# Two transformer layers on eight cores: ScalarE adds every feed-forward bias, one subtraction moves ahead of the first denominators, and TensorE runs more dummy columns ahead of the first scores

## The chip, the cores and the metric

The kernel runs on the eight NeuronCores of one Trainium2 chip. Each core computes one of the eight batch rows on its own; the cores exchange nothing. The metric is the device time of one execution in microseconds, and it is that of the slowest core.

## The reference, cut to what matters

For each batch row, x is 128 tokens by 128 features and the context 120 tokens by 128 features. Four residual or final steps follow one another:

```python
x = x + xattn0(ctx, ctx, layernorm(x))        # 16 heads of 8, softmax(q k / sqrt(128)) v, then Wo
x = x + moe(layernorm(x))                     # 2 shared + 16 routed experts of width 64, top 4, gelu
x = x + xattn1(layernorm(x), ctx, mask)       # one head, masked softmax
h = layernorm(x)
q, k, v = fff_q(h), fff_k(h), fff_v(h)        # three "fast feed-forward" networks
x = x + softmax(q @ k.T / sqrt(128)) @ v

def fff(h):                                   # a tree of 15 nodes picks one of 16 leaves for each token
    sel = one_hot(leaf(h))
    hidden = relu(h @ w1[leaf] + b1[leaf])    # computed here for all 16 leaves of width 64
    return (hidden * sel) @ w2 + sel @ b2
```

Everything is float32. The part the change touches most is `hidden * sel`: for three networks it is 3 x 16 x 64 = 3072 hidden rows by 128 tokens.

## The kernel before, in words

The whole row sits in SBUF; each tile is at most 128 partitions wide. There are no loops over tiles of the input: the program is one hand-written sequence for each engine, and the order on an engine is the order of the text. Engines wait for one another by semaphores (`wait_ge`, `then_inc`). All weights are fetched by ten DMAs at the start; nine of them from the SyncE queue and that of x from ScalarE's.

**The start (lines 540 to 560).** TensorE first runs dummies: `warm(count, width)` (L534) multiplies a zero tile by a zero tile into a PSUM bank that nobody reads. One has `width` columns, 512 unless stated. Between the dummies stand the few matmuls that lead to the first scores: the fold of the query and key weights (L546), the transposition of the centred x (L551), the spread of rstd over the partitions (L554), the query matmul (L557). VectorE scales the queries (L408), and the scores (L563, four heads' groups in rows of 32) and transposed scores (L568) follow.

**The first attention (lines 571 to 630).** The sixteen heads are handled in four parts p. VectorE takes the negated maximum of part p (L388, on semaphore `s_nm`). TensorE adds it to the transposed scores by a matmul with a 16-bit identity: `less_max(p)` (L575), four matmuls. ScalarE then takes the exponential of part p (L313, `s_p`). TensorE adds up denominators with `denominators(p)` and values with `values(p)`; both are `attend` (L582), eight float32 matmuls each, and wait for the exponential of their part. VectorE takes the reciprocal once the last denominators are there (`s_den`), and TensorE goes on with L632.

**The last feed-forward (lines 707 to 784).** The 3072 hidden rows are 24 chunks of 128, in six groups g of four chunks (512 columns of one PSUM bank). Network `4 * g // 8` owns group g: groups 0 and 1 are q, 2 and 3 are k, 4 and 5 are v. Groups 0 and 1 are computed from the not yet normalised x (L710) and are later multiplied by rstd on VectorE (`scale_raw`, L496, `s_scaled`); the others come normalised from `ffn_up(g)` (L735, `s_fup`). `taken` (L501) is the choice of leaves, as 0 or 1. For each group two things are due: bias and relu, and the product with `taken`. Before the change they are shared out so:

```python
BY_DVE = (0, 3, 5)   # VectorE: add of the bias (L507), then max(.,0) * taken (L511)
BY_ACT = (2, 1, 4)   # ScalarE: Relu with bias, a pass for each chunk (L355); GpSimd: the product (L296)
```

The tiles `biased` and `hid` are separate for each group. `ffn_down(g)` (L750) then adds the group into its network's accumulator with eight matmuls, in the order 0, 1, 2, 3, first half of 4. With a network complete, its result is copied out: q by ScalarE (L363), k by VectorE (`kT`, L520), v by VectorE (L526). The self scores (L776) need q and k; between the steps of that last softmax TensorE runs the rest of groups 4 and 5. L530 adds everything up on VectorE, and the output DMA follows.

`read(g)` (L723) is the wait that keeps `ffn_up(4)` and `ffn_up(5)` from overwriting the banks of groups 0 and 1: for both it is a wait for `s_scaled`.

## Time and profile before

| | us |
|---|---|
| median of 3 runs (lowest, highest) | 47.44 (47.44, 47.59) |
| the profiled execution | 47.43 |
| its span on the slowest core (core 3) | 45.4 |
| spans of cores 0 to 7 | 44.0, 45.3, 43.2, 45.4, 43.9, 43.6, 43.0, 44.1 |
| busy on core 3: TensorE, VectorE, ScalarE, GpSimd | 39.0, 24.3, 18.0, 16.4 |

The profile is one execution. A span runs from a core's first to its last instruction; the execution's time also has what lies around it. Unless a core is named, rows are those of the slowest core. In a timeline, neighbouring instructions of one line are merged: the second figure reaches from the first one's start to the last one's end, and in square brackets stands the engine's idle time ahead of them with what ended it. Matmuls are pipelined, so one ends some 0.2 to 0.3 us after it starts while the next starts earlier; the distance from start to start tells the pace.

### The profile page before, as it was taken

The page shows a single profiled execution, that of the slowest core. Times are in us where ns is not written, and L with a number is a line of the kernel's source. Part 1 is how long each engine was busy: PE and PEld are TensorE (multiplying, and loading weights), DVE is VectorE, ACT ScalarE, POOL GpSimd, SP SyncE. Part 2 cuts the span into 40 slices and gives each one's busy share as a digit, 9 for nine tenths or more (in the row PEclk, how much of TensorE's full clock was granted, in tenths as well). Part 3 has the DMA queues.
Part 4 walks back from the last instruction along what each step waited for, and adds up shares of the span by engine and source line. Part 5 has one row for each costly group of instructions (what it writes and reads, how often), then busy time and mean ns, then how long its engine had stood idle before and what let it go on. Part 6 is the DMA issues. An engine that isn't in the chain of part 4 may idle for free.

```text
span 45.4 us, 903 instructions; the slowest of 8 cores (43.0 to 45.4 us)
## 1 busy us (share of the span) xinstructions
PE 39.0 (86%) x327; PEld 29.3 (65%) x327; DVE 24.3 (54%) x65; ACT 18.0 (40%) x51; POOL 16.4 (36%) x44
## 2 busy tenths in 40 slices
PE   1999999997999988999999699999992699999400
PEld 1226642976678756999924199788990699987200
DVE  0025120799807346729755565376999998221320
ACT  0949400008560744999942520007696002015000
POOL 4995182000195039892531003500569920000000
PEclk9999999999999999999999999999999999999995
DMA  0222998799999998998300000000000000000001
GB/s 0 64 60 57 198 248 202 157 319 299 307 373 313 314 339 249 325 346 303 130 11 0 0 14 0 7 0 0 0 0 0 0 0 0 0 0 0 0 0 57
DMA packets 1503, 5.33 MB, mean 117 GB/s; under 512 B 175, under 2 KB 860, under 8 KB 1244
## 3 DMA queue, kind: packets, MB, share of 16 engines
q1 hardware_dynamic: 1356, 5.21, 38.6%
q10 hardware_dynamic: 144, 0.08, 0.6%
q8 instruction: 2, 0.03, 0.3%
q14 instruction: 1, 0.01, 0.1%
HBM read 5.22 MB, written 0.07 MB: 116 GB/s over the span
## 4 chain that ended last, share of the span: by engine, by line
PE 72%; DVE 13%; issue 5%; ACT 3%; DVEq 0%
PE bank L750 12%; PE bank L537 8%; PE bank L582 5%; PE bank L661 5%; PE bank L676 5%; PE bank L563 4%; PE bank L710 4%; PE bank L568 4%; DVE biased L507 4%; DVE hid L511 3%; PE bank L575 3%; PE bank L735 2%; PE bank L546 2%; PE bank L557 1%; ACT probT L313 1%
## 5 line engine op out<-in xcount | busy, mean ns | idle before, releaser
L537 PE MATMUL bank<-zero 128*128 128x512 f16 (+3 forms) x18 | 6.4, 458 | 1.0 <-DVE zero L392 1.0
L296 POOL TENSOR_TENSOR hid<-biased,taken 128x512 f32<-128x512 f32 x3 | 3.9, 1307 | 3.6 <-ACT biased L355 3.6
L750 PE MATMUL bank<-hid,w_sb 128*128 128x128 f32 x32 | 3.8, 278 | 1.3 <-DVE hid L511 1.3
L750 PEld LDWEIGHTS bank<-hid,w_sb 128*128 128x128 f32 x32 | 3.6, 192 | 1.5 <-DVE hid L511 1.5
L313 ACT ACTIVATE probT<-bank 120x512 f32<-120x512 f32 x4 | 2.3, 597 | 5.5 <-PE bank L575 5.4
L222 POOL TENSOR_TENSOR rstd<-ve,minushalf 128x1 f32<-128x1 f32 x3 | 1.7, 568 | 7.5 <-DVE ve L376 7.5
L735 PE MATMUL bank<-x3nT,w_sb 128*128 128x128 f32 x32 | 4.3, 283 | 0.0
L735 PEld LDWEIGHTS bank<-x3nT,w_sb 128*128 128x128 f32 x32 | 3.8, 191 | 0.3 <-issue 0.2
L355 ACT ACTIVATE biased<-bank,pc 128x128 f32<-128x128 f32 x8 | 2.3, 362 | 3.9 <-PE bank L735 3.9
L537 PEld LDWEIGHTS bank<-zero 128*128 128x128 f16 x18 | 2.2, 127 | 2.4 <-issue 1.1
L388 DVE TENSOR_REDUCE negmax<-bank 128x4 bf16<-128x480 f32 x4 | 2.4, 649 | 2.1 <-PE bank L563 2.1
L511 DVE SCALAR_TENSOR_TENSOR hid<-biased,taken 128x512 f32<-128x512 f32 x3 | 3.2, 1059 | 0.1
L661 PE MATMUL bank<-x1nT,up_sb 128*128 128x128 f32 x18 | 2.4, 279 | 0.2 <-DVE x1nT L384 0.2
L568 PEld LDWEIGHTS bank<-qT,keys_by 32*120 32x120 f32 x32 | 2.0, 319 | 0.9 <-issue 0.9
L661 PEld LDWEIGHTS bank<-x1nT,up_sb 128*128 128x128 f32 x18 | 2.2, 191 | 0.4 <-issue 0.4
L266 POOL TENSOR_TENSOR downc<-down_sb,downc 128x768 f32<-128x768 f32 (+1 forms) x2 | 2.3, 1158 | 0.1
L750 PE MATMUL bank<-w_sb,hid 128*128 128x128 f32 x16 | 2.3, 275 | 0.0
L710 PE MATMUL bank<-x3cT,w_sb 128*128 128x128 f32 x16 | 2.2, 281 | 0.0
L263 POOL TENSOR_SCALAR downc<-dsum 128x9 f32<-128x9 f32 x1 | 0.3, 279 | 5.2 <-DVE dsum L415 5.2
L710 PEld LDWEIGHTS bank<-x3cT,w_sb 128*128 128x128 f32 x16 | 2.0, 194 | 0.1
L676 PE MATMUL bank<-downc,gated 128*128 128x129 f32 x16 | 2.0, 280 | 0.0
L563 PE MATMUL bank<-keys_by,qT 32*128 32x480 f32 x8 | 2.0, 1083 | 0.1
(185 smaller groups left out, 80.1 us busy)
## 6 DMA issues: line engine op xcount, KB each, us to landing
w_sb<-in_w SPq DMA_DIRECT2D x2, 1536.0 KB, 14.6
down_sb<-in_down SPq DMA_DIRECT2D x1, 576.0 KB, 6.1
up_sb<-in_up SPq DMA_DIRECT2D x1, 576.0 KB, 9.5
pc<-in_packc SPq DMA_DIRECT2D x1, 318.0 KB, 7.1
pv<-in_packv SPq DMA_DIRECT2D x1, 192.0 KB, 2.7
leafb_sb<-in_leafb SPq DMA_DIRECT2D x1, 192.0 KB, 9.5
xw<-in_x ACTq DMA_DIRECT2D x1, 74.0 KB, 2.3
ctxT_sb<-in_ctxT SPq DMA_DIRECT2D x1, 64.0 KB, 2.1
```

The costliest lines, as they stand in the source:

```text
L296: pool.tensor_tensor(hid[:, 4 * g:4 * g + 4, :], biased[:, 4 * g:4 * g + 4, :], taken_of(g), ALU.mult).then_inc(s_hp, 1)
L313: act.activation(probT[:, p, :], SCT[p][0:S2, :], ACT.Exp, scale=SCALE).then_inc(s_p, 1)
L388: dve.tensor_reduce(negmax[:, p, :], SC[p][:, 0:GROUPS * S2].rearrange("t (j k) -> t j k", k=S2), AX.X, ALU.max, negate=True).then_inc(s_n ...
L511: dve.scalar_tensor_tensor(hid[:, 4 * g:4 * g + 4, :], biased[:, 4 * g:4 * g + 4, :], 0.0, taken_of(g), ALU.max, ALU.mult).then_inc(s_hv, 1)
L537: pe.matmul(where[:, 0:width], zero[:, :].broadcast_to([128, 128]), zero[:, :].broadcast_to([128, width]), start=True, stop=True)
L563: pe.matmul(SC[p][:, 0:GROUPS * S2], qT0[32 * p:32 * p + 32, :], keys_by[32 * p:32 * p + 32, :, :].rearrange("d j k -> d (j k)"), start=Tr ...
L568: pe.matmul(SCT[p][0:S2, j * T:(j + 1) * T], keys_by[32 * p:32 * p + 32, j, :], qT0[32 * p:32 * p + 32, :], start=(j == 0), stop=False, ti ...
L661: last = pe.matmul(UP[i][:, (c - c0) * T:(c - c0 + 1) * T], up0_sb[:, c * 128:(c + 1) * 128], src[:, :], start=True, stop=True)
L676: return pe.matmul(Y1[:, 0:DM], src[:, c, :], downc[:, c, :], start=first, stop=last)
L710: done = pe.matmul(FUP[c // 4][:, c % 4 * T:(c % 4 + 1) * T], w1_sb[:, c * 128:(c + 1) * 128], xcT[3][:, :], start=True, stop=True)
L735: last = pe.matmul(FUP[g % 4][:, i * T:(i + 1) * T], w1_sb[:, c * 128:(c + 1) * 128], xnT[3][:, :], start=True, stop=True)
L750: return pe.matmul(FACC[net][:, 0:128], *((w, act) if net < 2 else (act, w)), start=start, stop=stop)
```

## The change

Three edits are made together.

1. Ahead of the first scores the dummies become 6 x 512 at the start, 256 after the fold, 512 after the transposition, 512 after the spread of rstd (a new one), 512 after the query matmul: 4864 columns in place of 3584.
2. In the first attention TensorE's order becomes subtraction 0, 1, 2, denominators 0, subtraction 3, denominators 1, values 0, denominators 2, values 1, denominators 3, values 2, values 3.
3. In the last feed-forward ScalarE adds the bias and takes relu for all six groups, in the order 2, 0, 1, 3, 4, 5. GpSimd takes the products of groups 2 and 3, VectorE those of 0, 1, 4 and 5 with a plain tensor_tensor. `ffn_down` runs in the order 2, 0, 1, 3, first half of 4. The wait in `ffn_up` is written out as `s_scaled`, as it was in effect.

```diff
--- before.py
+++ after.py
@@ -31,8 +31,9 @@
 GATE_AT = 2
 NETS, LEAVES, NODES, DEPTH = 3, 16, 15, 4
 CH = 8
-BY_DVE = (0, 3, 5)
-BY_ACT = (2, 1, 4)
+BIASED = (2, 0, 1, 3, 4, 5)
+BY_POOL = (2, 3)
+BY_DVE = (0, 1, 4, 5)
 RAW = 2
 PARTS = 3
 EPS = 1e-5
@@ -175,8 +176,8 @@
         s_leaf, s_nd, s_right, s_cnt, s_taken = (
             sem("leaf_step"), sem("node_scores"), sem("node_right"), sem("leaf_counts"), sem("leaves_taken"))
         s_rb3, s_raw, s_scaled = sem("rstd3_taken"), sem("raw_up"), sem("raw_scaled")
-        s_fup, s_ba, s_bv, s_hp, s_hv, s_net, s_q, s_k, s_v = (
-            sem("ffn_up"), sem("biased_act"), sem("biased_dve"), sem("hidden_pool"), sem("hidden_dve"), sem("net_out"), sem("q_taken"), sem("k_taken"), sem("v_taken"))
+        s_fup, s_ba, s_hp, s_hv, s_net, s_q, s_k, s_v = (
+            sem("ffn_up"), sem("biased"), sem("hidden_pool"), sem("hidden_dve"), sem("net_out"), sem("q_taken"), sem("k_taken"), sem("v_taken"))
         s_ss, s_sm, s_se, s_sr, s_spT, s_sT2, s_so, s_x3f, s_out = (
             sem("self_scores"), sem("self_max"), sem("self_exp"), sem("self_reciprocal"), sem("self_pT_psum"), sem("self_pT"),
             sem("self_out"), sem("x3_full"), sem("out_ready"))
@@ -291,8 +292,8 @@
             pool.tensor_scalar(x3full[:, :], xc[3][:, 0:D], xc[3][:, D:DM], p1rec[:, :], ALU.add, ALU.mult).then_inc(s_x3f, 1)
 
             pool.wait_ge(s_taken, 1)
-            for i, g in enumerate(BY_ACT):
-                pool.wait_ge(s_ba, i + 1)
+            for g in BY_POOL:
+                pool.wait_ge(s_ba, BIASED.index(g) + 1)
                 pool.tensor_tensor(hid[:, 4 * g:4 * g + 4, :], biased[:, 4 * g:4 * g + 4, :], taken_of(g), ALU.mult).then_inc(s_hp, 1)
 
         @block.scalar
@@ -356,7 +357,7 @@
                                           bias=pc[:, C_B1 + k:C_B1 + k + 1])
                 last.then_inc(s_ba, 1)
 
-            for g in BY_ACT:
+            for g in BIASED:
                 bias_relu(g)
 
             act.wait_ge(s_net, 1)
@@ -502,20 +503,10 @@
                               ALU.is_ge).then_inc(s_taken, 1)
             scale_raw(1)
 
-            def hidden(g, src):
-
-                dve.tensor_tensor(biased[:, 4 * g:4 * g + 4, :], src, pc[:, C_B1 + 4 * g:C_B1 + 4 * g + 4, None].broadcast_to([128, 4, T]),
-                                  ALU.add).then_inc(s_bv, 1)
-                dve.wait_ge(s_bv, BY_DVE.index(g) + 1)
-                dve.wait_ge(s_taken, 1)
-                dve.scalar_tensor_tensor(hid[:, 4 * g:4 * g + 4, :], biased[:, 4 * g:4 * g + 4, :], 0.0, taken_of(g), ALU.max, ALU.mult
-                                         ).then_inc(s_hv, 1)
-
-            dve.wait_ge(s_scaled, 1)
-            hidden(0, scaled[:, 0:4, :])
-            for g in BY_DVE[1:]:
-                dve.wait_ge(s_fup, g - RAW + 1)
-                hidden(g, FUP[g % 4][:, :].rearrange("p (c t) -> p c t", t=T))
+            dve.wait_ge(s_taken, 1)
+            for g in BY_DVE:
+                dve.wait_ge(s_ba, BIASED.index(g) + 1)
+                dve.tensor_tensor(hid[:, 4 * g:4 * g + 4, :], biased[:, 4 * g:4 * g + 4, :], taken_of(g), ALU.mult).then_inc(s_hv, 1)
             dve.wait_ge(s_net, 2)
             dve.tensor_copy(kT[:, :], FACC[1][:, 0:T]).then_inc(s_k, 1)
             dve.wait_ge(s_ss, 1)
@@ -538,24 +529,24 @@
                               stop=True)
 
             pe.wait_ge(s_zero, 1)
-            warm(5)
-            warm(1, width=256)
+            warm(6)
 
             pe.wait_ge(s_x, 16)
             pe.wait_ge(s_wqt, 1)
             pe.matmul(FOLD[:, 0:D], wqt[:, :, :].rearrange("k h e -> k (h e)"),
                       xw[:, None, X_WK:X_WK + HD].broadcast_to([128, HEADS, HD]), start=True, stop=True).then_inc(s_fold, 1)
-            warm(1, width=128)
+            warm(1, width=256)
             pe.wait_ge(s_id, 2)
             pe.wait_ge(s_x0c, 1)
             pe.transpose(X0T_P[:, 0:T], x0b[:, 0:D], ident[:, :]).then_inc(s_x0Tp, 1)
-            warm(1, width=256)
+            warm(1)
             pe.wait_ge(s_r0, 1)
             pe.transpose(RB0[:, 0:T], rstd[:, 0:1].broadcast_to([T, 128]), ident[:, :]).then_inc(s_rb0p, 1)
+            warm(1)
             pe.wait_ge(s_wqk, 1)
             pe.wait_ge(s_x0T, 1)
             pe.matmul(QT0_P[:, 0:T], wqk[:, :], x0T[:, :], start=True, stop=True).then_inc(s_qp, 1)
-            warm(1, width=384)
+            warm(1)
             pe.wait_ge(s_qT0, 1)
             pe.wait_ge(s_keys, GROUPS)
 
@@ -618,13 +609,13 @@
             pe.wait_ge(s_center, 2)
             pe.matmul(WOC_P[:, :], pv[:, V_WO:V_WO + 128], center[:, :], start=True, stop=True).then_inc(s_wocp, 1)
             less_max(1)
+            less_max(2)
             denominators(0)
-            less_max(2)
+            less_max(3)
             denominators(1)
-            less_max(3)
             values(0)
+            denominators(2)
             values(1)
-            denominators(2)
             denominators(3)
             values(2)
             values(3)
@@ -720,16 +711,9 @@
             pe.wait_ge(s_xn, 2)
             pe.matmul(NODE[0:NETS * NODES, 0:T], pc[:, C_ND:C_ND + NETS * NODES], xnT[3][:, :], start=True, stop=True).then_inc(s_nd, 1)
 
-            def read(g):
-
-                if g < RAW:
-                    pe.wait_ge(s_scaled, g + 1)
-                else:
-                    pe.wait_ge(*((s_ba, BY_ACT.index(g) + 1) if g in BY_ACT else (s_bv, BY_DVE.index(g) + 1)))
-
             def ffn_up(g):
                 if g >= 4:
-                    read(g - 4)
+                    pe.wait_ge(s_scaled, g - 3)
                 for i in range(4):
                     c = 4 * g + i
                     last = pe.matmul(FUP[g % 4][:, i * T:(i + 1) * T], w1_sb[:, c * 128:(c + 1) * 128], xnT[3][:, :],
@@ -751,7 +735,7 @@
 
             def ffn_down(g, i0=0, i1=4):
                 net = 4 * g // CH
-                pe.wait_ge(*((s_hp, BY_ACT.index(g) + 1) if g in BY_ACT else (s_hv, BY_DVE.index(g) + 1)))
+                pe.wait_ge(*((s_hp, BY_POOL.index(g) + 1) if g in BY_POOL else (s_hv, BY_DVE.index(g) + 1)))
                 pe.wait_ge(s_w2, 16)
                 for k in range(4 * g + i0, 4 * g + i1):
                     last = net_add(net, w2_sb[:, k, :], hid[:, k, :], False, k % CH == CH - 1)
@@ -768,7 +752,7 @@
                 net_add(net, ldown[:, net, :], taken[:, net, :], True, False)
             ffn_up(4)
             ffn_up(5)
-            for g in range(4):
+            for g in BIASED[0:4]:
                 ffn_down(g)
             ffn_down(4, 0, 2)
             pe.wait_ge(s_q, 1)
```

## Rows read from the trace of the kernel before

**Rows 1.** The page: its span, the chain's shares, the granted clock in 40 slices (tenths).
```profile
span 45.4 us, 903 instructions; the slowest of 8 cores (43.0 to 45.4 us)
...
PEclk9999999999999999999999999999999999999995
...
PE 72%; DVE 13%; issue 5%; ACT 3%; DVEq 0%
```

**Rows 2.** Timeline, core 3, TensorE, start: start us, us, engine, line, operation, tiles, count.
```profile
0.98 2.53 PE L537 MATMUL bank<-zero 128*128 128x512 f16 x6 [0.98 <-DVE zero L392]
3.55 0.77 PE L546 MATMUL bank<-xw,wqt 128*128 128x128 f32 x2
4.11 0.31 PE L537 MATMUL bank<-zero 128*128 128x128 f16 x1
...
4.43 0.42 PE L537 MATMUL bank<-zero 128*128 128x256 f16 x1
4.76 0.48 PE L554 MATMUL bank<-ident,rstd 128*128 128x128 f32 x1
5.09 0.77 PE L557 MATMUL bank<-x0T,wqk 128*128 128x128 f32 x2
...
6.24 1.98 PE L563 MATMUL bank<-keys_by,qT 32*128 32x480 f32 x8
```

**Rows 3.** Timeline, core 7, first scores and last sum.
```profile
6.27 1.56 PE L563 MATMUL bank<-keys_by,qT 32*128 32x480 f32 x8
...
41.73 0.35 DVE L530 SCALAR_TENSOR_TENSOR out_sb<-bank,p2rec,x3full 128x128 f32<-128x128 f32 x1 [0.71 <-PE bank L784]
```

**Rows 4.** Timeline, core 5, the same two.
```profile
6.26 1.09 PE L563 MATMUL bank<-keys_by,qT 32*128 32x480 f32 x8 [0.19 <-DVE qT L408]
...
41.26 0.35 DVE L530 SCALAR_TENSOR_TENSOR out_sb<-bank,p2rec,x3full 128x128 f32<-128x128 f32 x1 [0.71 <-PE bank L784]
```

**Rows 5.** Timeline, core 3, last sum.
```profile
43.08 0.35 DVE L530 SCALAR_TENSOR_TENSOR out_sb<-bank,p2rec,x3full 128x128 f32<-128x128 f32 x1 [0.71 <-PE bank L784]
```

**Rows 6.** Timeline, core 7, TensorE in the first attention.
```profile
9.84 0.43 PE L582 MATMUL bank<-probT,ones 120*32 120x128 f32 x8 [0.28 <-ACT probT L313]
10.20 0.43 PE L575 MATMUL bank<-identh,negmax 128*120 128x128 f16 x4
...
12.83 0.49 PE L632 MATMUL bank<-center,pc 128*128 128x129 f32 x2
```

**Rows 7.** Timeline, core 3, TensorE in the last feed-forward.
```profile
32.30 2.00 PE L735 MATMUL bank<-x3nT,w_sb 128*128 128x128 f32 x16
35.61 3.84 PE L750 MATMUL bank<-hid,w_sb 128*128 128x128 f32 x32 [1.31 <-DVE hid L511]
```

**Rows 8.** Timeline, core 3, VectorE in the last feed-forward.
```profile
32.38 1.59 DVE L507 TENSOR_TENSOR biased<-scaled,pc 128x512 f32<-128x512 f32 x1
...
35.48 0.68 DVE L507 TENSOR_TENSOR biased<-bank,pc 128x512 f32<-128x512 f32 x1
...
39.49 0.29 DVE L520 COPY kT<-bank 128x128 f32<-128x128 f32 x1 [1.04 <-PE bank L750]
```

**Rows 9.** Timeline, core 7, maxima on VectorE, exponentials on ScalarE.
```profile
8.43 1.78 DVE L388 TENSOR_REDUCE negmax<-bank 128x4 bf16<-128x480 f32 x3
...
9.10 1.10 ACT L313 ACTIVATE probT<-bank 120x512 f32<-120x512 f32 x2 [3.53 <-PE bank L575]
```

**Rows 10.** Timeline, core 3, ScalarE's bias groups; the page's row of them.
```profile
30.98 1.14 ACT L355 ACTIVATE biased<-bank,pc 128x128 f32<-128x128 f32 x4 [3.87 <-PE bank L735]
32.49 1.28 ACT L355 ACTIVATE biased<-scaled,pc 128x128 f32<-128x128 f32 x4 [0.38 <-DVE scaled L496]
33.68 1.11 ACT L355 ACTIVATE biased<-bank,pc 128x128 f32<-128x128 f32 x4
...
L355 ACT ACTIVATE biased<-bank,pc 128x128 f32<-128x128 f32 x8 | 2.3, 362 | 3.9 <-PE bank L735 3.9
```

**Rows 11.** Timeline, core 3, GpSimd's first product.
```profile
32.27 1.16 POOL L296 TENSOR_TENSOR hid<-biased,taken 128x512 f32<-128x512 f32 x1 [3.22 <-ACT biased L355]
```

## The prediction

> **What bounds the kernel now.** I read the page's span and chain first, then TensorE in order of time from the start, the same stretch on other cores, and last the stage that the diff rewrites on all four engines. The chain is TensorE for 72% of the span [rows 1], so what counts is at which speed TensorE runs and where it stands still.
>
> Speed. On core 3, which sets the time, the first six dummies take 2.53 us [rows 2]: five of 512 columns and one of 256 are 2816 columns, 0.43 us for 512, the 1.2 GHz level. The page's granted clock reads full there as everywhere [rows 1], so the level must be read from durations. The first scores (L563) take 1.98 us on core 3, 1.56 on core 7, 1.09 on core 5 [rows 2 to 4], half and full speed (2.4 GHz) at the ends: same instructions, same start (6.24 to 6.27), but the clock rose before them on core 5, during them on core 7, and after them on core 3. From the scores to the last sum (L530) it is 35.00 us on core 5 (41.26 - 6.26), 35.46 on core 7, 36.84 on core 3 [rows 2 to 5]. All three have the same stages after that. Time at half speed costs half its length, so core 7 rose about 2 x 0.46 after its scores began, near 7.2, and core 3 about 2 x 1.84 after, near 9.9. Between 7.2 and 9.9 none of the eight rose.
>
> Standing still. In the attention, TensorE waits 0.28 us for the first exponentials (9.84, L582) [rows 6]. In the last stage it has issued the last L735 by about 34.15 (16 from 32.30, 2.00 us with the end of the last) and gets the first hidden product only at 35.61, an idle time of 1.31 us [rows 7], because VectorE takes 1.59 us over group 0's bias and the 1.64 from there to 35.61 over its product, while the add of a later group takes 0.68 [rows 8].
>
> **A. The dummies.** 4864 columns ahead of the scores for 3584. Core 3 at the slow level, start to start: six of 512 last 2.56 us, from 0.98 to 3.54, just clear of the fold at 3.55. The dummy after the fold starts at 4.11 and takes 0.21 (was 0.11), the transposition 0.22 (4.43 - 4.11 less that 0.11), so it is 4.54; 512 columns bring 4.97 where the spread of rstd started at 4.76; 0.22 for it and 0.43 for the new dummy give 5.62 for the query matmul, where it was 5.09. The scores follow that by 1.15 (6.24 - 5.09) [rows 2]; the dummy behind it ends at 5.62 + 0.56 (two passes, as the fold from 3.55 to 4.11) + 0.43 = 6.61, under the VectorE step that they wait for. Scores start at 6.77, 0.53 late. Ends of this cost: 0.53, and 0 where the clock has risen early enough for waits to hide it.
>
> What it buys. From 0.98 to 6.24 TensorE's own slots are 2.99 (dummies) + 0.56 + 0.22 + 0.22 + 0.56 = 4.55 of 5.26 us, 0.71 of holes; afterwards 5.61 of 5.79, 0.18. The cores that rose late are those that stood at half speed through these holes; past the scores, with the engine filled, all rose. I take it that closing them leaves no core later than core 7 was, near 7.2. That core then loses (7.2 - 6.77)/2 = 0.21: L530 at 6.77 + 35.00 + 0.21 = 41.98, against 43.08 on core 3 [rows 5], 1.10 us less. Ends: 1.31 less (all cores up before 6.77), and 0.27 more (core 3 rises at 9.9 as now: 0.53 late, half of it not run at half speed later).
>
> **B. Third subtraction ahead of the first denominators.** Its input, the third maximum, is there at about 9.64 (three from 8.43 in 1.78 us, 0.57 apart) [rows 9], while TensorE idles to 9.84. Ten blocks, eight of products and two subtractions, stand from 9.84 to 12.83: 2.99 us. Those at a change between the two kinds cost 0.36 (9.84 to 10.20 [rows 6]), four of them; the other six average (2.99 - 1.44)/6 = 0.26, so a change costs 0.10. Moved, the subtraction starts near 9.78 (the first exponential, 0.60 from 9.10, ended at 9.70, and TensorE began 0.14 later [rows 6, 9]), 0.06 ahead; it follows its like, so it enters at half the price of a change, 0.05; and the first order's second pair of changes shrinks by one, 0.10. Together 0.2. The exponentials, 0.6 each, keep ahead, since the third has its input earlier. Ends: 0 (TensorE merely waits elsewhere) and 0.35. On what follows nothing is late next: the reciprocal on VectorE begins when the denominators end.
>
> **C. Biases on ScalarE.** ScalarE has 0.38 us of idle time between its groups now and nothing from 34.8 on. A group of four from PSUM takes 1.11, one pass 0.362, so passes start 0.25 apart and the next group 1.00 later; one from SBUF takes 1.28 and has the next start 1.19 later (33.68 - 32.49) [rows 10]. In order 2, 0, 1, 3, 4, 5 the groups start at 30.98, 31.98, 33.17, 34.36, 35.36, 36.36, and the last ends at 37.47. Inputs are there each time: the last L735 is through at 34.3, the second scaling before the 32.49 at which ScalarE reads it now.
> Products: GpSimd's group 2 ends at 33.43 as now, its group 3 at 35.47 + 0.15 + 1.16 = 36.78 (0.15 from ScalarE's 32.12 to its start now) [rows 11]. VectorE has 0.68 for a product, a TENSOR_TENSOR like the uncovered add [rows 8]: group 0 to 34.0, group 1 to 35.2, group 4 to 37.2, group 5 from 37.51 to 38.19. TensorE starts group 2 at 34.15, and at 0.92 for eight matmuls (32 in 3.84 us, 0.16 of it the end of the last [rows 7]) comes to groups 0, 1, 3 at 35.07, 35.99, 36.91, each after its product. So the 1.31 us of idle time goes. What is late next is the copy of kT, queued on VectorE behind group 5's product: 38.24, where TensorE alone would allow 34.15 + 3.88 = 38.03 (39.49 - 35.61). It starts at 39.49 now [rows 8]: 1.25 less, and a new idle time of some 0.3 to 0.5 ahead of the self scores. After them no instruction is changed, and the waits of L735 on the scalings are the same two as before. Ends: 1.46 less (TensorE's own pace), 0.3 more (the second rival).
>
> Here a rule speaks against the change. The trace has 1.00 to 1.19 us a group on ScalarE against 0.68 for an uncovered add on VectorE. The Trainium skill, "ScalarE: Activation LUTs", Rules for kernel authors, would have relu and add on VectorE, not ScalarE. The trace agrees on the price per group (0.68 against 1.00); by the rule ScalarE would become the pace of the stage, which is the third rival below.
>
> **Sum.** 43.08 - 1.10 - 0.20 - 1.25 = 40.53 for L530. To the end of the span it is 2.33 more (45.4 - 43.08), and the profiled execution's 47.43 lies 2.03 beyond its span: 44.88, say 44.9 us. The median of 47.44 agrees with that execution, so nothing is added.
>
> **Rivals.**
> 1. Late rise stays on one core of eight. For it: the rises are spread over several us with nothing in the code that sets them, and 0.18 us of holes stay. Against it: cores 5 and 7 rose with all the holes. Core 3 then has 6.77 + 35.00 + (9.9 - 6.77)/2 = 43.34, less 1.45, plus 4.35: 46.2 us. Chance 0.10.
> 2. The products of VectorE and GpSimd hinder one another. For it: the add of 1.59 us at 32.38 lies under GpSimd's product from 32.27 to 33.43, and takes 0.68 without. Four products of 1.6: 33.3, 34.9, 36.5, 38.1, kT at 39.8, 0.3 later than now. Against it: GpSimd has two products left, and only the end of group 3's lies beside one of VectorE's. 44.88 + 1.25 + 0.3 = 46.4 us. Chance 0.04.
> The Trainium skill, "SBUF — State Buffer", section SBUF: two separate sides, calls it an exclusive lock held for a whole instruction; the trace agrees (33.43 + 0.68 = 34.11 for an add that ended at 33.97). By that rule VectorE's group 4 would wait until 36.78 and end at 37.5, still ahead of group 5, and the sum stays.
> 3. ScalarE is the pace: every group at the 1.19 of an SBUF source ends the chain at 38.2 and has kT at 39.0, a gain of 0.5: 45.6 us. For it: the chain leaves VectorE no slack at its last link. Against it: four of the six groups have the PSUM source that was measured at 1.00. Chance 0.07.
> 4. Slower: the new dummies shift the scores, and with them the rise, on the slowest core by a further step. Each us of delay costs 0.5; B and C save 1.45, the shift costs 0.27. It decides from a rise at 9.9 + (1.45 - 0.27)/0.5 = 12.3 us on. One step as long as the empty one of 2.7 us, to 12.6, gives 43.08 + 0.27 - 1.45 + 1.35 = 43.25, 47.6 us. Against it: from 6.8 on the engine is as filled as before, when all had risen by 9.9. Chance 0.04.
>
> **How the numbers follow.** My forecast has 0.75, its own range 44.3 to 45.4 (A between 1.31 and 0.8, B 0 to 0.35, C 0.9 to 1.46). Rival 3 lies within the range; rivals 1, 2 and 4 with 0.18 lie beyond its end at 46.0, which is where B and C both fall short by 0.55 each: 44.3 to 46.0. 0.3% is 0.14 us, what can be told from no change. Slower by more: 0.05 (rival 4, and 1 and 2 together); within: 0.02; faster 0.93.
>
> **What would show it.** A: L563 at 6.7 to 6.8 on the slow cores, 1.5 us or less on every core, and spans of the cores within about 1 us of one another. B: no idle time before the first L582, from the end of the third maximum to L632 3.0 us or less (9.64 to 12.83 is 3.19 now). C: the first hidden matmul within 0.1 us of the last L735, kT behind group 5's product, six groups on ScalarE back to back. Wrong if a core's first scores again take 1.98 us, if kT starts under 0.7 us earlier in relation to L735, or if the scores start over 0.6 us late.

## The result and the profile after

The changed kernel takes 44.41 us (median of four executions, 44.18 to 44.47) where the kernel before takes 47.44 (47.39 to 47.59): a ratio of 0.936, interval 0.931 to 0.940, 3.0 us less. The forecast was 44.9, its range 44.3 to 46.0. All three edits gave more than was argued for them: those of the start and of the last feed-forward some more, that of the attention about twice its size.

The profiled execution took 44.18 us, 42.2 of them the span of core 6; the eight spans are 42.0, 41.5, 41.9, 42.1, 41.7, 42.2, 42.2 and 41.5. They now lie within 0.7 us of one another, where they lay 2.4 apart before. First the page after: span, granted clock in 40 slices, and the chain that ended last by engine (the page is that of core 5, which ended 0.06 us ahead of core 6).

```profile
span 42.2 us, 912 instructions; the slowest of 8 cores (41.5 to 42.2 us)
...
PEclk9999999999999999999999999999999999999985
...
PE 61%; ACT 17%; DVE 12%; issue 3%; DVEq 0%
```

TensorE's share of the chain fell from 72% [rows 1] to 61%, and ScalarE holds 17% of it: the last feed-forward is no longer TensorE's. The granted clock reads full again until the last slices, so here too the speed of the start has to be read from durations.

Next the timeline of TensorE on core 6 at the start and its last sum on VectorE (columns: start, time, engine, line, operation; in brackets the idle time ahead and what ended it).

```profile
0.98 2.74 PE L528 MATMUL bank<-zero 128*128 128x512 f16 x6 [0.98 <-DVE zero L393]
3.52 0.71 PE L536 MATMUL bank<-xw,wqt 128*128 128x128 f32 x2
4.02 0.42 PE L528 MATMUL bank<-zero 128*128 128x256 f16 x1
...
4.88 0.42 PE L544 MATMUL bank<-ident,rstd 128*128 128x128 f32 x1
5.09 0.63 PE L528 MATMUL bank<-zero 128*128 128x512 f16 x1
5.52 0.63 PE L548 MATMUL bank<-x0T,wqk 128*128 128x128 f32 x2
...
6.53 1.21 PE L554 MATMUL bank<-keys_by,qT 32*128 32x480 f32 x8
```
...and of VectorE:

```profile
39.93 0.35 DVE L521 SCALAR_TENSOR_TENSOR out_sb<-bank,p2rec,x3full 128x128 f32<-128x128 f32 x1 [0.70 <-PE bank L768]
```

Four things are to be seen. Up to the query matmul the distances from start to start are the instructions' own (0.43 for 512 columns, 0.21 for the float32 matmul of one pass), so there is no hole; before, 0.33 us stood between the dummy of 256 columns at 4.43 and the spread of rstd at 4.76, for 0.21 of work. The 4.76, 5.09 and 6.24 of [rows 2] have become 4.88, 5.52 and 6.53. The first scores start 0.29 later than on core 3 before. They take 1.21 us, against the 1.98 and 1.09 that half and full speed give [rows 2, 4]: 0.12 over full speed, so about 0.24 at half speed, and the clock rose near 6.8. And the last sum starts at 39.93, against 43.08 [rows 5].

Core 7 has the scores at full speed, so it shows the stages after them free of the clock. Its start, first attention and last sum:

```profile
4.92 0.38 PE L528 MATMUL bank<-zero 128*128 128x512 f16 x1
5.13 0.38 PE L548 MATMUL bank<-x0T,wqk 128*128 128x128 f32 x2
...
5.90 1.09 PE L554 MATMUL bank<-keys_by,qT 32*128 32x480 f32 x8 [0.17 <-DVE qT L409]
...
8.34 0.94 PE L566 MATMUL bank<-identh,negmax 128*120 128x128 f16 x8
9.21 0.42 PE L573 MATMUL bank<-probT,ones 120*32 120x128 f32 x8
9.57 0.43 PE L566 MATMUL bank<-identh,negmax 128*120 128x128 f16 x4
9.93 0.43 PE L573 MATMUL bank<-probT,ones 120*32 120x128 f32 x8
...
11.60 0.49 PE L623 MATMUL bank<-center,pc 128*128 128x129 f32 x2
...
39.17 0.35 DVE L521 SCALAR_TENSOR_TENSOR out_sb<-bank,p2rec,x3full 128x128 f32<-128x128 f32 x1 [0.70 <-PE bank L768]
```

A dummy of 512 columns takes 0.21 us here (4.92 to 5.13), so this core was at full speed well ahead of its scores; core 1 is like it. The rises of the eight cores are thus spread from near 4 us to near 6.8, and the late end is what sets the time.

And core 5 of the kernel before, the same stretch, as the counterpart (the rows around these are in [rows 4]):

```profile
9.37 0.43 PE L582 MATMUL bank<-probT,ones 120*32 120x128 f32 x8 [0.28 <-ACT probT L313]
...
12.35 0.49 PE L632 MATMUL bank<-center,pc 128*128 128x129 f32 x2
```

From the scores to the matmul behind the attention (L632, now L623) core 5 took 12.35 - 6.26 = 6.09, core 7 takes 11.60 - 5.90 = 5.70: edit B gave 0.39. From the scores to the last sum it is 33.27 (39.17 - 5.90) against 35.00: B and C together gave 1.73.

The last feed-forward. The chain on core 6 (start, time, engine, what it wrote, line):

```profile
29.17 6.55 ACT biased L356 x24
...
35.74 0.69 DVE hid L509
```

Then TensorE, VectorE and GpSimd on the same core:

```profile
30.50 2.00 PE L719 MATMUL bank<-x3nT,w_sb 128*128 128x128 f32 x16
32.34 3.76 PE L734 MATMUL bank<-hid,w_sb 128*128 128x128 f32 x32
...
36.78 0.46 PE L760 MATMUL bank<-kT,qT 128*128 128x128 f32 x2 [0.24 <-DVE kT L511]
```

```profile
31.57 0.69 DVE L509 TENSOR_TENSOR hid<-biased,taken 128x512 f32<-128x512 f32 x1 [0.91 <-ACT biased L356]
...
34.71 0.72 DVE L509 TENSOR_TENSOR hid<-biased,taken 128x512 f32<-128x512 f32 x1 [1.36 <-ACT biased L356]
35.74 0.69 DVE L509 TENSOR_TENSOR hid<-biased,taken 128x512 f32<-128x512 f32 x1 [0.31 <-ACT biased L356]
36.35 0.28 DVE L511 COPY kT<-bank 128x128 f32<-128x128 f32 x1
```

```profile
33.73 1.16 POOL L297 TENSOR_TENSOR hid<-biased,taken 128x512 f32<-128x512 f32 x1 [2.11 <-ACT biased L356]
```

TensorE no longer stands still ahead of the first hidden product (L734 at 32.34, no bracket; 1.31 in [rows 7]). All six groups' biases are one unbroken run of 24 passes on ScalarE, 6.55 us. VectorE waits for ScalarE ahead of each product in these rows, takes group 5's at 35.74 and copies kT only behind it, at 36.35; TensorE waits 0.24 us for that copy. From the start of the last 16 L719 to the copy it is 5.85 (36.35 - 30.50), where it was 7.19 (39.49 - 32.30 [rows 7, 8]): edit C gave 1.34.

The sum by the two slowest cores, from core 3 before to core 6 after: scores 0.29 later; half-speed loss past the start of the scores 1.84 before and 0.14 after (33.40 from the scores to the last sum, less the 33.26 of core 1, the least of the eight), 1.70 less; B and C 1.74 less (35.00 - 33.26). Together -3.15, and 43.08 - 39.93 is 3.15. The rest of the span and of the execution is as before, 2.3 us behind that start and 2.0 outside.

### The profile page after: what moved, and what is told of

Read it like the earlier page. It is cut to its first block, busy times and chain, and to the rows that moved or that the text cites. A ratio compares the mean times of both kernels' runs of the same rounds, so it can differ in the third digit from the quotient of the medians.

```text
span 42.2 us, 912 instructions; the slowest of 8 cores (41.5 to 42.2 us)
## 1 busy us (share of the span) xinstructions
PE 37.1 (88%) x328; PEld 28.7 (68%) x328; DVE 21.0 (50%) x63; ACT 21.0 (50%) x63; POOL 14.9 (35%) x43
## 4 chain that ended last, share of the span: by engine, by line
PE 61%; ACT 17%; DVE 12%; issue 3%; DVEq 0%
ACT biased L356 16%; PE bank L528 12%; PE bank L652 5%; PE bank L667 5%; PE bank L573 5%; PE bank L701 5%; DVE negmax L389 4%; PE bank L734 3%; PE bank L554 3%; PE bank L719 3%; PE bank L566 2%; DVE hid L509 2%; PE bank L691 1%; PE bank L768 1%; PE bank L760 1%
## 5 line engine op out<-in xcount | busy, mean ns | idle before, releaser
L528 PE MATMUL bank<-zero 128*128 128x512 f16 (+1 forms) x19 | 7.7, 501 | 1.0 <-DVE zero L393 1.0
L356 ACT ACTIVATE biased<-bank,pc 128x128 f32<-128x128 f32 x16 | 4.3, 397 | 3.9 <-PE bank L719 3.9
L719 PE MATMUL bank<-x3nT,w_sb 128*128 128x128 f32 x32 | 4.3, 283 | 0.0
L509 DVE TENSOR_TENSOR hid<-biased,taken 128x512 f32<-128x512 f32 x4 | 2.8, 700 | 3.0 <-ACT biased L356 3.0
L297 POOL TENSOR_TENSOR hid<-biased,taken 128x512 f32<-128x512 f32 x2 | 2.3, 1163 | 5.3 <-ACT biased L356 5.3
L719 PEld LDWEIGHTS bank<-x3nT,w_sb 128*128 128x128 f32 x32 | 3.8, 191 | 0.3 <-issue 0.2
L734 PE MATMUL bank<-hid,w_sb 128*128 128x128 f32 x32 | 3.8, 276 | 0.0
L734 PEld LDWEIGHTS bank<-hid,w_sb 128*128 128x128 f32 x32 | 3.7, 192 | 0.0
L356 ACT ACTIVATE biased<-scaled,pc 128x128 f32<-128x128 f32 x8 | 2.4, 407 | 0.0
L734 PE MATMUL bank<-w_sb,hid 128*128 128x128 f32 x16 | 2.3, 276 | 0.0
L734 PEld LDWEIGHTS bank<-w_sb,hid 128*128 128x128 f32 x16 | 2.0, 191 | 0.0
```

The costliest lines, as they stand in the source:

```text
L297: pool.tensor_tensor(hid[:, 4 * g:4 * g + 4, :], biased[:, 4 * g:4 * g + 4, :], taken_of(g), ALU.mult).then_inc(s_hp, 1)
L356: last = act.activation(biased[:, k, :], scaled[:, k, :] if g < RAW else FUP[g % 4][:, k % 4 * T:(k % 4 + 1) * T], ACT.Relu, bias=pc[:, C_ ...
L509: dve.tensor_tensor(hid[:, 4 * g:4 * g + 4, :], biased[:, 4 * g:4 * g + 4, :], taken_of(g), ALU.mult).then_inc(s_hv, 1)
L528: pe.matmul(where[:, 0:width], zero[:, :].broadcast_to([128, 128]), zero[:, :].broadcast_to([128, width]), start=True, stop=True)
L719: last = pe.matmul(FUP[g % 4][:, i * T:(i + 1) * T], w1_sb[:, c * 128:(c + 1) * 128], xnT[3][:, :], start=True, stop=True)
L734: return pe.matmul(FACC[net][:, 0:128], *((w, act) if net < 2 else (act, w)), start=start, stop=stop)
```

## The experiments

### Each edit alone

The dummies alone, on the kernel before:

```diff
-            warm(5)
-            warm(1, width=256)
+            warm(6)
...
-            warm(1, width=128)
+            warm(1, width=256)
...
-            warm(1, width=256)
+            warm(1)
...
+            warm(1)
...
-            warm(1, width=384)
+            warm(1)
```

> The kernel before with the new dummies alone (4864 columns for 3584); the attention's order and the last feed-forward are as before. Theory, the 3.0 us gained are the sum of three parts that do not touch one another: dummies 1.4, order 0.4, biases 1.3. Then this one takes 46.0 us (45.8 to 46.3), no core's first scores take 1.98 us, the scores start at about 6.5 on cores where the clock rises late, and the spans of the eight cores lie within 1 us. Rival, the dummies do nothing for the clock, and no core rose late in the profiled execution by chance: then the scores start 0.3 later and the time is 47.5 to 47.7 us.

Measured: 46.01 us (45.82 to 46.02), ratio 0.970 (0.966 to 0.974), so 1.37 us less. The eight spans are 43.3 to 44.0. TensorE's timeline on the slowest core, core 3:

```profile
5.63 0.60 PE L557 MATMUL bank<-x0T,wqk 128*128 128x128 f32 x2
...
6.62 1.09 PE L563 MATMUL bank<-keys_by,qT 32*128 32x480 f32 x8 [0.17 <-DVE qT L408]
```

The scores take 1.09, so even the slowest core has full speed ahead of them, and they start 0.37 later than the 6.24 to 6.27 of the cores before [rows 2 to 4]. What the dummies buy is this: in these four executions none of the eight cores rises late.

The order of the first attention alone:

```diff
-            denominators(0)
             less_max(2)
-            denominators(1)
+            denominators(0)
             less_max(3)
+            denominators(1)
             values(0)
-            values(1)
             denominators(2)
+            values(1)
```

> The kernel before with the third subtraction ahead of the first denominators alone. Theory: 0.40 us from the first scores to L632, all of it kept to the end, so 47.0 us (46.9 to 47.2). Rival, the gain of the order shows only where the clock is already at its upper level: on the slowest core, which is at the lower level there, VectorE's maxima are far ahead, the subtraction fills the whole 0.28 us that TensorE waits, and the gain is 0.5 or more: 46.9 us or less. A third view, the order merely moves the wait: 47.4 us.

Measured: 46.72 us (46.56 to 47.17), ratio 0.988 (0.980 to 0.995): 0.66 us less, more than the 0.39 that cores at full speed show above. The slowest core is a late one in the kernel before and in this one (scores of 1.98 us on core 6), and on such a core the edit is worth more; the run after the next shows it in rows. The highest of the four, 47.17, is the profiled one: on its core 6 the fold began at 4.10 instead of 3.5, as x had landed late there (2.8 us after its issue).

The biases on ScalarE alone (the third edit of the change, with the dummies and the attention's order as before):

> The kernel before with the biases on ScalarE and the products shared between GpSimd and VectorE, alone. Theory: the idle time of 1.31 us ahead of the first hidden matmul goes and about 0.24 comes back ahead of the self scores; 46.1 us (46.0 to 46.3). Rival, part of it needs the other edits: under 1.0 us, 46.5 us or more.

Measured: 46.10 us (45.93 to 46.14), ratio 0.972 (0.969 to 0.975): 1.28 us less, the 1.25 of the forecast within its error. Two of the eight cores, with spans of 44.0 and 44.1, rose late; three of the others end by 41.9. From the matmul behind the attention to the last sum it is 27.56 to 27.59 us on all eight cores, where it was 28.90 to 28.92. So this edit takes 1.33 from a late core as from an early one, and it doesn't touch the start.

### All but the dummies

The kernel after, with the five lines of dummies as they were (3584 columns):

```diff
-            warm(6)
+            warm(5)
+            warm(1, width=256)
...
-            warm(1, width=256)
+            warm(1, width=128)
...
-            warm(1)
+            warm(1, width=256)
...
-            warm(1)
...
-            warm(1)
+            warm(1, width=384)
```

> The changed kernel with the dummies of before. Theory: some core of eight rises late in nearly every execution, at about 10 us, and the time is 45.7 to 45.8 us, 1.3 to 1.4 above the changed kernel; spans of the cores spread over 2 us or more, in three groups. Rival, the shorter attention moves what follows and the dummies matter less: under 45.2 us.

Measured: 45.37 us (45.07 to 45.48), ratio 0.957 (0.952 to 0.962). TensorE on core 7, the only late core of the profiled execution (span 43.4; the other seven 41.4 to 41.8):

```profile
6.24 1.98 PE L554 MATMUL bank<-keys_by,qT 32*128 32x480 f32 x8
...
10.40 0.61 PE L566 MATMUL bank<-identh,negmax 128*120 128x128 f16 x8
11.07 0.42 PE L573 MATMUL bank<-probT,ones 120*32 120x128 f32 x8
...
13.46 0.49 PE L623 MATMUL bank<-center,pc 128*128 128x129 f32 x2
```

Here is the whole effect of the clock in one execution. Seven cores end 0.2 us earlier on average than those of the changed kernel (41.7 against 41.9), since their scores are not delayed; the eighth has its scores at half speed (1.98), and the execution is as slow as the eighth. Without the dummies the time is 0.96 us longer than with them (45.37 - 44.41), not 1.37 as in the first run. A part of that is in the attention. The rows of core 3 before, also late and with its scores at 6.24 too:

```profile
10.51 0.39 PE L575 MATMUL bank<-identh,negmax 128*120 128x128 f16 x4
...
14.16 0.49 PE L632 MATMUL bank<-center,pc 128*128 128x129 f32 x2
```

From the second subtraction to the matmul behind the attention it is 3.65 us there (14.16 - 10.51), as on every core of the kernel before, early or late. In the new order it is 3.06 on this late core (13.46 - 10.40), 3.05 on the five late cores of the order's own run, and 3.26 on early ones (11.60 - 8.34 on core 7 of the changed kernel). So B gives a late core 0.60 and an early one 0.39. The cause stands in the L566 rows of two subtractions each: this core goes through them without a stop (10.40, eight matmuls in 0.61), since at half speed TensorE comes to the third after its maximum is there; core 7 of the changed kernel has to wait for it between them (8.34, eight in 0.94). The gains of the edits alone, 1.37 + 0.66 + 1.28 = 3.31, exceed the 3.03 of all of them by 0.28, and 0.21 of it is this: the order is priced on a late core while there is one. It is also half of the 0.41 between 1.37 and 0.96; the other half is not resolved.

### The changed kernel on the chip of the later runs

> The changed kernel itself, as the measure for the three that follow on the same chip: 44.4 us (44.2 to 44.5). Scores at 6.5 at the latest, no core's first scores over 1.3 us.

Measured: 44.27 us (44.19 to 44.47) with the kernel before at 47.43, ratio 0.933 (0.931 to 0.935). This is what the following runs are compared with. In the executions of the kernel before that ran beside all these experiments, 108 of 320 core spans in 40 executions were 44.9 us or more, which is a late rise; two executions had none, and took 45.9 and 45.57. In nine executions of the changed kernel, 72 core spans, there was none. With all runs that have its dummies throughout (also the dummies alone and the three runs on the copy of kT below, 30 executions) it was 2 of 240: spans of 44.1 and 43.7, in executions that were not traced. So the late rise became rare and did not vanish. Its going is the dummies' gain, and its size, 1.5 to 1.9 us by those two executions, less the delay.

### How much the holes matter

Half of the dummy behind the transposition and half of the new one:

```diff
-            warm(1)
+            warm(1, width=256)
             pe.wait_ge(s_r0, 1)
...
-            warm(1)
+            warm(1, width=256)
             pe.wait_ge(s_wqk, 1)
```

> The changed kernel with 256 in place of 512 columns after the transposition and after the spread of rstd (4352 columns in all). On the critical path these two are the ones that delay the query matmul. Theory, only the holes matter and nearly all are closed: the scores start 0.25 us earlier on late cores (6.25 to 6.3), no core rises after 7.2, and the time is 44.2 to 44.35 us. Rival, the clock needs the columns in the stretch before the scores: a core of the late group (first scores 1.98 us long) comes back in some executions, and the median lies at 44.6 to 45.4 us.

Measured: 44.32 us, ratio 0.930 (0.927 to 0.934), not told apart from the changed kernel. Its single executions run from 43.85 to 46.46. On the slowest core whose x was in time (core 3) the scores began at 6.36, 0.17 earlier, and took 1.35, so the clock rose near 6.9 instead of 6.8, and the two cancel. The execution of 46.46 is the one that was profiled, and shows something else. TensorE on its core 1 (span 44.7), and the DMA of x from that core's list of transfers (size, us from issue to landing):

```profile
0.98 2.74 PE L528 MATMUL bank<-zero 128*128 128x512 f16 x6 [0.98 <-DVE zero L393]
4.69 0.77 PE L536 MATMUL bank<-xw,wqt 128*128 128x128 f32 x2 [0.96 <-ACT wqt L303]
...
7.49 1.98 PE L554 MATMUL bank<-keys_by,qT 32*128 32x480 f32 x8
...
xw<-in_x ACTq DMA_DIRECT2D x1, 74.0 KB, 3.4
```

x landed 3.4 us after its issue, where it takes 2.1 to 2.3 in the profile of the changed kernel. The fold waited 0.96 us for what is made from it, and the scores began at 7.49, all at half speed (1.98). The late rise was back on this core, although the six dummies ahead of the fold were all there. The span is 2.5 us over the others' 42.2: the scores start 1.1 later than theirs, and the rest is the clock. One core of one execution, with two of the later dummies halved, doesn't tell which of the two brought it back. What it does show is that dummies of a fixed count cover a fixed start, and the 0.96 us of a late input is a hole that they leave open.

The changed kernel without the new dummy behind the spread of rstd (4352 columns):

```diff
             pe.transpose(RB0[:, 0:T], rstd[:, 0:1].broadcast_to([T, 128]), ident[:, :]).then_inc(s_rb0p, 1)
-            warm(1)
             pe.wait_ge(s_wqk, 1)
```

> The changed kernel without the one dummy that is new, behind the spread of rstd (4352 columns). Theory: it is the hole between the spread and the query matmul, where TensorE stands for operands, that made the slow group; a core with first scores of 1.98 us comes back, and most executions lie at 45.0 to 45.5 us. Rival, what counts is that the stretch before the fold and the one behind the transposition are filled; then it is 44.1 to 44.3 us, since the query matmul comes 0.2 to 0.4 us earlier.

Measured: 44.13 us as the median of four: 43.95, 44.01, 44.25, and one of 113 us. That one was the profiled one: TensorE took 1.5 to 3 times as long for the same matmuls on all eight cores, while VectorE's instructions took their usual time, so its trace says nothing of the change, and there is no ratio to go by. In the other three no core was late (spans up to 42.2), against the theory that this very hole makes the late cores; three executions are few.

The two ends of the start as before (2816 columns ahead of the fold and 128 behind it), the rest as after (4480 columns):

```diff
-            warm(6)
+            warm(5)
+            warm(1, width=256)
...
-            warm(1, width=256)
+            warm(1, width=128)
```

> The changed kernel with the two early dummies as before (2816 columns in the first block, 128 behind the fold), so a hole of 0.2 us ahead of the fold is back; 4480 columns. Theory: the holes count together, and 0.2 us more of them are not enough to bring the late group back: 44.1 to 44.4 us. Rival, the early ones are the ones that matter: late cores, 45.0 us or more.

Measured: 44.27 us (44.03 to 45.89, seven executions). Mostly as the changed kernel, but in one execution a core had 43.9, in another 43.0: a late rise comes back now and then, as it does with all the dummies in place (2 of 240). With the dummies of before it was 108 of 320. So the set as a whole makes the late rise rare, and taking one piece of it away did not bring it back as it was. These runs don't separate the number of columns from the length of the holes, and their counts are too small to rank them.

### The copy of kT

kT's copy ahead of group 5's product on VectorE:

```diff
             for g in BY_DVE:
+                if g == 5:
+                    dve.wait_ge(s_net, 2)
+                    dve.tensor_copy(kT[:, :], FACC[1][:, 0:T]).then_inc(s_k, 1)
                 dve.wait_ge(s_ba, BIASED.index(g) + 1)
...
-            dve.wait_ge(s_net, 2)
-            dve.tensor_copy(kT[:, :], FACC[1][:, 0:T]).then_inc(s_k, 1)
```

> The changed kernel with the copy of kT ahead of group 5's product on VectorE. Theory, the self scores wait for kT because it is queued behind that product: the copy starts 0.2 us earlier after the last L719, the self scores 0.2 earlier, 44.2 us. Rival, the product then comes too late for the second half of the hidden matmuls and gives it back: 44.4 us, with TensorE waiting for VectorE between the self scores and the output.

Measured: 44.13 us, ratio 0.927 (0.924 to 0.930); one of the six executions took 46.13, with one core of 44.1. VectorE and TensorE on core 5, the slowest of the profiled one:

```profile
36.17 0.29 DVE L510 COPY kT<-bank 128x128 f32<-128x128 f32 x1 [0.70 <-PE bank L735]
36.38 0.68 DVE L512 TENSOR_TENSOR hid<-biased,taken 128x512 f32<-128x512 f32 x1
```

```profile
30.52 2.00 PE L720 MATMUL bank<-x3nT,w_sb 128*128 128x128 f32 x16
...
36.61 0.46 PE L761 MATMUL bank<-kT,qT 128*128 128x128 f32 x2
```

The copy runs at 36.17, 5.65 after the L720 that started at 30.52, and the self scores (L761) start at 6.09 behind it with no bracket; in the changed kernel it was 5.85, and 6.28 (36.78 - 30.50). The product of group 5 follows at 36.38 and hinders nobody. So 0.2 us of the wait was the queue of VectorE, and it is kept to the end: from the matmul behind the attention to the last sum seven of the eight cores take 27.35 to 27.40, where the changed kernel takes 27.56 to 27.59. Run again on its own:

> The changed kernel with the copy of kT ahead of group 5's product, timed again. Theory: the traces gave 0.23 us at the copy and 0.22 to the end on every core, so 44.1 us (43.9 to 44.2) against 44.3 to 44.4 for the changed kernel, a ratio of 0.930 to the kernel before. Rival, the earlier median of 44.13 against 44.27 was scatter: 44.3 us.

Measured: 44.05 us, with the kernel before at 47.42; five of the six executions lie between 43.97 and 44.07, and one took 68.74, all eight cores alike.

Group 5's bias and product on VectorE, between those of groups 1 and 4, with ScalarE doing five groups:

```diff
-BIASED = (2, 0, 1, 3, 4, 5)
+BIASED = (2, 0, 1, 3, 4)
 BY_POOL = (2, 3)
-BY_DVE = (0, 1, 4, 5)
+BY_DVE = (0, 1, 5, 4)
...
+                if g == 5:
+                    dve.wait_ge(s_fup, 4)
+                    dve.tensor_tensor(biased[:, 20:24, :], FUP[1][:, :].rearrange("p (c t) -> p c t", t=T),
+                                      pc[:, C_B1 + 20:C_B1 + 24, None].broadcast_to([128, 4, T]), ALU.add).then_inc(s_bv, 1)
+                    dve.wait_ge(s_bv, 1)
+                    dve.scalar_tensor_tensor(hid[:, 20:24, :], biased[:, 20:24, :], 0.0, taken_of(5), ALU.max, ALU.mult
+                                             ).then_inc(s_hv, 1)
+                    continue
```

> The changed kernel with group 5's bias and product on VectorE between groups 1 and 4, where VectorE idles 1.4 us; ScalarE has five groups. Theory, ScalarE's six groups set the last product and by it the copy of kT: the copy then starts 0.2 us earlier, as soon as TensorE's group 3 is through, 44.2 us. Rival, TensorE is already the pace and ScalarE's end is without effect: 44.4 us.

Measured: 44.31 us, ratio 0.931 (0.928 to 0.935); one of the six executions took 45.85, with one core of 43.7. In the trace the copy of kT comes 5.66 after the last first-layer matmuls began (36.29 - 30.63 on core 5), the same 0.2 earlier as above; the time doesn't tell it from the changed kernel. Taking ScalarE off the chain for one group is worth no more than putting the copy ahead of it, since from there TensorE alone sets the pace.

### Both improvements together

The copy first, and no dummy behind the spread of rstd:

> The changed kernel with the copy of kT ahead of group 5's product and without the new dummy behind the spread of rstd (4352 columns). Theory: the copy gives its 0.22 us here too, the missing dummy brings the query matmul and the scores 0.1 to 0.3 us forward on the cores that rise late, and the remaining fill is enough, so no core has first scores of 1.98 us when x arrives in time: 43.9 us (43.7 to 44.1). Rival, the three undisturbed executions without that dummy were too few to show a late core that comes back now and then: the median 44.1 with executions at 45 to 46 us.

Measured: 43.85 us (43.71 to 44.06, six executions), the kernel before at 47.52 beside it: 0.923 by the medians, where the changed kernel had 0.936 and 0.933 on its chips. No core of the six executions rose late (spans of the profiled one 41.3 to 41.7). TensorE at its start on core 0:

```profile
4.93 0.42 PE L545 MATMUL bank<-ident,rstd 128*128 128x128 f32 x1
5.17 0.77 PE L548 MATMUL bank<-x0T,wqk 128*128 128x128 f32 x2
5.73 0.62 PE L529 MATMUL bank<-zero 128*128 128x512 f16 x1
6.33 1.09 PE L554 MATMUL bank<-keys_by,qT 32*128 32x480 f32 x8
```

The query matmul is at 5.17 and the scores at 6.33, 0.35 and 0.2 earlier than on the slowest core of the changed kernel, and seven of the eight cores have them at full speed (the eighth takes 1.19). This version beats both kernels.

## Why the prediction was right, and which terms were off

**What bounds the kernel.** Right. TensorE's speed up to 10 us and its idle time in the last feed-forward were what the change took away.

**A, the dummies.** The mechanism held in the profiled execution: the slowest core's rise moved ahead of or into its first scores, and none took 1.98. Over all runs the late rise became rare and was not removed (2 of 240 core spans), and whether by the columns or by the closed holes is not separated. The size was off, 1.41 by the trace (1.70 less 0.29) against 1.10, for two reasons. The first is the delay of the scores, put at 0.53 and measured 0.29. The query matmul came at 5.52 and not 5.62, and the scores 1.01 behind it and not 1.15. Two rows give the second of these: with a dummy ahead of it, the query matmul's slot is 0.42 (5.52 to 5.94, the next dummy's start in the same timeline), without one it is 0.56 (5.17 to 5.73 in the last experiment). The weight loads of the same two traces say where the 0.14 lies: with the dummy, the load for the query matmul starts 0.43 ahead of it (5.09), under the dummy; without it the load starts at 5.14, 0.03 ahead, and the matmul's second pass comes 0.35 behind the first instead of 0.21. The second reason is the latest rise, put at core 7's 7.2, which came at 6.8.

**B, the third subtraction.** Right in kind, half its size: 0.20 predicted, 0.39 measured on cores at full speed. Two terms of the sum were too small. The moved subtraction was to start 0.06 ahead of where the first denominators stood, because it was put 0.14 behind the end of the first exponential, for which it doesn't wait. It starts as soon as the third maximum is there: on core 7 of the changed kernel that ends at 8.80 and the subtraction's first matmul is at 8.85, 2.95 after the scores, where the first denominators stood at 3.11 (9.37 - 6.26). So it is 0.16 ahead. And the ten blocks from there to the matmul behind the attention take 2.75 (11.60 - 8.85) instead of 2.98, 0.23 less, where 0.15 was put. Three of them cost the 0.36 of a change between the two kinds instead of four (8.85 to 9.21 to 9.57 to 9.93), and a change costs 0.12: that is 0.12, where 0.10 and another 0.05 for the entry at half price were put. The other blocks average (2.75 - 1.08)/7 = 0.24 and not 0.26, 0.11 less over six of them, and this was put at nothing. Most of it is a wait that the prediction did not have. ScalarE's exponentials on core 5 before and on core 7 after:

```profile
10.19 1.32 ACT L313 ACTIVATE probT<-bank 120x512 f32<-120x512 f32 x2 [0.47 <-PE bank L575]
```

```profile
8.26 2.37 ACT L314 ACTIVATE probT<-bank 120x512 f32<-120x512 f32 x4 [2.87 <-PE bank L566]
```

Before, the fourth exponential ended at 11.51 and the fourth denominators began at 11.56, some 0.08 later than the block ahead of them would have let them. Now it ends at 10.63, and they begin at 10.83 with nothing to wait for. On a late core, where nothing waits for the maximum, the edit is worth 0.60; the prediction's upper bound of 0.35 was worked out from core 7 alone.

**C, the biases on ScalarE.** Right: 1.25 predicted for the copy of kT, 1.34 measured on core 6, and 1.28 by the time of the edit alone. The chain came as laid out: six groups back to back on ScalarE, L734 behind L719 without idle time, kT behind group 5's product. The six groups took 6.55 us where the prediction planned 6.49 (37.47 - 30.98), and the copy came 0.61 behind the start of group 5's product (36.35 - 35.74) where 0.73 was planned. The wait ahead of the self scores is 0.24; 0.3 to 0.5 was predicted.

What these runs don't settle is why the first hidden product came so late before. VectorE took 1.59 us for group 0's add [rows 8] and then 1.55 for its product, where the same two instructions take 0.68 and 0.69 for the last group; here is the product:

```profile
34.01 1.55 DVE L511 SCALAR_TENSOR_TENSOR hid<-biased,taken 128x512 f32<-128x512 f32 x1
```

Both began under a product of GpSimd's (32.27 to 33.43 and 33.85 to 35.01). Without that cover group 0 would have been through near 33.8, before TensorE was free for it at 34.15, so an order that merely kept GpSimd's products away from it might have saved the 1.31 us too. No run tries it.

The rule weighed there, of the Trainium skill, "ScalarE: Activation LUTs", Rules for kernel authors, is relu and add on VectorE. The run of this edit alone went against it here by 1.28 us, although each group costs ScalarE more: what counted was what the first hidden product had to wait for on VectorE, and not the price. The prices per group are as the prediction had them.

**The rivals.** The first, a late rise on one core, did not come in nine executions of the changed kernel. It came in two others with the same dummies, whose cause was not traced, in one whose x was late, and in one with shorter first dummies. The second fell: the product of group 4 lies over the end of GpSimd's (34.71 to 35.43 beside 33.73 to 34.89) and took 0.72, where 0.69 is the usual, and not 1.6. It ended 0.54 after GpSimd's (35.43 and 34.89), as the long add of the kernel before did (33.97 and 33.43 [rows 8, 11]), so VectorE still waits for GpSimd here; there is only 0.18 left to wait for. With the exclusive lock of the Trainium skill, "SBUF — State Buffer", section SBUF: two separate sides, both rows agree. The third, ScalarE as the pace, was right that ScalarE sets the chain, 6.55 us of it, and wrong by its size: the groups with a PSUM source kept their 1.00. The fourth needed a rise past 12.3 and fell.

**The outside and the range.** The profiled executions before and after both lie 2.0 over their span, and 2.3 of the span lies behind the last sum in both. The upper end of the forecast's own range was not added up: A at 0.8, B at 0 and C at 0.9 give 45.7 and not 45.4. The measured time lies near the lower end, where all three edits give their most. On the profiled cores the terms were short by 0.31, 0.19 and 0.09, all the same way, and B and A gave more than the most that was allowed for them.

## What to carry to other kernels

The metric is the slowest core, so ask what sets the spread of the cores first: here one core or more came up to full speed some 3 us after the others, which cost it 1.8 us, and the granted-clock record did not show it; the durations of one instruction on all cores did. Fill TensorE's start (here a third more columns and no hole of note took late cores from 108 of 320 to 2 of 240), and count the hole that a late input makes too. And when work moves from a busy engine to an idle one, compare what each step has to wait for and not the price alone: ScalarE did a group in 1.00 to 1.19 us that VectorE did in 0.68, and the kernel won 1.3 us; then look for what is left queued in front of the next step (the copy of kT), which is where the last 0.2 us lay.

## What the runs showed of the hardware that was not expected

- A dummy of 512 columns ahead of a float32 matmul at half speed takes 0.14 us off the slot of that matmul (0.42 against 0.56), whose weight load then starts 0.43 us ahead of it instead of 0.03. So a dummy ahead of real work costs less than its own slot.
- A core that stood idle for 0.96 us near 4 us, after six dummies at half speed, was 2.5 us slower than the others (with two of the later dummies halved): its clock had not risen when the scores ended at 7.49 + 1.98.
- On the cores of one execution of the changed kernel the clock rose at times from near 4 us (512 columns in 0.21 us on cores 1 and 7) to near 6.8 (core 6).
- Gains of edits in one kernel are not additive when one of them sits behind the clock: B is 0.60 behind a late rise and 0.39 behind an early one.
- In the whole of the stretch before the rise the granted-clock row reads full, while equal instructions take 1.98 and 1.09 us.
- In three cases an instruction of VectorE that begins under a product of GpSimd's, both reading SBUF, ends 0.54 to 0.55 us behind that product, however far apart the two began: 33.97 behind 33.43 and 35.56 behind 35.01 in the kernel before, 35.43 behind 34.89 after.
- A block of eight 128-column float32 matmuls in the attention takes 0.22 to 0.24 us from start to start, and 0.36 when the next block is of the 16-bit kind.
